# Last tile in two parts, centred down weights, squares on ScalarE, subtractions on GpSimd, and a new order

## The chip, the cores and the metric
The kernel runs on eight cores of one Trainium2 chip, as one program with different data on each core. A core has five engines that run beside one another: TensorE multiplies matrices and writes PSUM, VectorE, ScalarE and GpSimd compute element by element (GpSimd not from PSUM), and SyncE issues transfers. They wait for each other through semaphores. The metric is the device time of the slowest core in microseconds; less is better.

## The reference
The input is a hidden state of 2 sequences of 2,048 tokens by 256 columns, in float32. `ln` is a layer norm without weights, `rms` a root-mean-square norm with weights.

```python
x = hidden
a = ln(x)
a = a + global_latent_attention(rms(a, norm1))   # 16 query heads, 4 key/value heads of 16 columns, causal
a = a + local_attention(rms(a, norm2))           # the same heads, a window of 64 tokens
x = x + ln(a)
z = quantise(ln(x))                              # blocks of 16 columns to FP4 steps, and back
h = silu(z @ quantise(w_gate).T) * (z @ quantise(w_up).T)      # 256 to 704 columns
x = x + ln(quantise(h) @ quantise(w_down).T)                   # 704 to 256 columns
```

Global keys and values come through a latent of 64 columns. Queries and keys are rotated by their position and normalised per head. Rounding to FP4 takes the largest magnitude of each block of 16 columns, divides by it, rounds to one of eight steps and multiplies by the scale again.

## The kernel before, in words
Four cores share a sequence. Each owns two chunks of 256 tokens, that is four tiles of 128 tokens, and a fifth tile, called the halo, which holds the 64 tokens ahead of each chunk. Index 0 to 4 of `xb` (the hidden state) and `x1` (the attention's running sum) are these tiles; the halo is index 1. Fourteen further tiles, `xk`, are the past tokens that the chunks may look at.

The stages, in order of time:

1. *Opening, to about 60 us.* `fold` multiplies the norm weights and a centring matrix into the projection `w1`; `take_w1` (VectorE) and `w1_copy` (ScalarE) bring it from PSUM. `qkv` projects the five own tiles. Per tile, `rotate` (VectorE) and `rot` (GpSimd) rotate, `square`, `lengths` and `root` give the head norms, `unit_q` (VectorE) and `unit_k` (GpSimd) scale, `turn` transposes on TensorE, and `q_copy` and `k_copies` bring the result back. `moments` (VectorE, line 1064) takes the mean and variance of a group of tiles with `bn_stats` and `bn_aggr`. `token_factor` and `residual` (GpSimd, lines 1408 and 1417) make factors from them, and `residual` writes ln(hidden) to `x1`. `kv` projects past tiles, four at a time.
2. *Attention, to about 184 us.* It is cut in 52 bursts. A burst is `scores` (TensorE, line 636), two exponentials of 128 x 1024 (`exps`, ScalarE, line 954) and `sums` (TensorE, line 704), which add weighted values into one PSUM bank, number 6. `take_own`, `take_past` and `take_late` (VectorE) free that bank at the end of each chain of bursts. In between, VectorE and GpSimd round the feed-forward weights in eight pieces of 544 columns: `round_weights` does six steps on VectorE, `scale_weights` three on GpSimd, and `turn_weights` transposes the piece in squares of 32. `wo`, `turn_x1`, `qkv2` and `turn2` carry finished tiles to the second attention.
3. *Second attention and feed-forward, to the end.* Tiles 0 and 1 start while the last global bursts run. A tile goes through `output`, `x2`, `moments0`, `root0`, `x3`, `moments1`, `root1`, `z`, `round_z`, `dequantise_z`, `turn_z`, `gate_up`, `gate`, `hid`, `round_h`, `dequantise_h`, `turn_h`, `hT_copies`, `down`, `moments2`, `root2f` and `y`. Bursts 50 and 51, the window of the fourth tile, stand in the middle of this. `gate_up` of the first two tiles goes in quarters of 352 columns through bank 7; of the last two in halves through two banks each. `root*` is a logarithm and an exponential (lines 1000 and 1002) on ScalarE; its input comes from `fmoments`, lines 1287 and 1288, on VectorE.

`fp4_step` (lines 219 to 233) holds the seven rounding steps on VectorE; the seventh, line 233, is the subtraction that ends an addition of a large number. `fp4_out` (lines 239 to 242) holds the second subtraction and the multiplication by the scale; it runs on GpSimd for the first three tiles and on VectorE for the last.

Each engine takes its steps from a queue in strict order. That order is written by hand in `PLAN`: a table of due times per step, which `planned` sorts for each engine. `SHARED` lists the order in which steps use bank 7, and a step waits until the one ahead of it in that list has been emptied. `BUSY` lists filler matmuls of 128 x 128 whose result nobody reads; 18 entries with 54 matmuls stand in the last 60 us, and each matmul is two instructions in the trace.

SyncE loads all inputs in one list. The feed-forward weights go over memory that held past tiles, so their load waits until all `bn_stats` and own projections are done. It then stores each finished tile.

## Time and profile before
| | |
|---|---|
| median of three runs | 263.41 us (263.38 to 265.19) |
| the profiled execution's own time | 262.19 us |
| its span, slowest core | 260.6 us (cores: 259.8 to 260.6) |
| TensorE busy | 220.9 us, 85% |
| VectorE busy | 179.8 us, 69% |
| ScalarE busy | 148.5 us, 57% |
| GpSimd busy | 95.4 us, 37% |
| mean granted TensorE clock of the cores | 0.962 to 0.977 |
| output store, issue to landing | 2.0 us |

The span runs from the first to the last instruction of one core; the execution's own time is a little more. A busy share is an average over stages with different limits. The granted clock is given in parts of 2.4 GHz, so 0.5 is the lower level, 1.2 GHz. The chain of waits follows the work that ended last back through whatever released it. "issue" in it is time for which the profile shows no wait.

### The profile page before, as it was taken

What the parts mean: (1) busy time and instruction counts of PE and PEld (TensorE: products, weight loads), DVE (VectorE), ACT (ScalarE), POOL (GpSimd) and SP (SyncE); (2) the same over time, 40 slices, a digit from 0 to 9 for tenths busy, and PEclk for the clock granted to TensorE, in tenths of its full rate; (3) what the DMA queues carried; (4) which work ended last, traced back from release to release, by engine and by line L of the source; (5) the groups of instructions that cost most, each with busy time, mean ns of one, the idle gap of its engine ahead of it and who ended that gap; (6) DMA issues with size and microseconds to landing.
All of it is one profiled execution on the core that took longest, in us unless ns stands there. A gap on an engine that the chain in (4) does not pass through costs nothing.

```text
span 260.6 us, 6344 instructions; the slowest of 8 cores (259.8 to 260.6 us)
## 1 busy us (share of the span) xinstructions
PE 220.9 (85%) x2080; PEld 128.8 (49%) x2080; DVE 179.8 (69%) x431; ACT 148.5 (57%) x264; POOL 95.4 (37%) x116
## 2 busy tenths in 40 slices
PE   5979757999967878999999899989869897957992
PEld 5647424655333333565444345344445476745871
DVE  3469568466999998688966253766667676895852
ACT  2176432675757675787888667977453626215320
POOL 3059989542536662252845011122110033044000
PEclk9999975999999999999999999999995999999997
DMA  6999009100000000000000000000000000000010
GB/s 137 276 331 318 13 3 296 46 4 0 3 0 3 0 4 4 3 3 0 3 3 3 3 1 3 0 3 1 3 0 1 4 0 0 3 0 20 4 40 20
DMA packets 4783, 10.11 MB, mean 39 GB/s; under 512 B 464, under 2 KB 2448, under 8 KB 4624
## 3 DMA queue, kind: packets, MB, share of 16 engines
q1 hardware_dynamic: 4336, 9.19, 11.2%
q10 hardware_dynamic: 416, 0.52, 0.8%
q8 instruction: 18, 0.29, 0.5%
q14 instruction: 13, 0.11, 0.2%
HBM read 9.18 MB, written 0.52 MB: 37 GB/s over the span
## 4 chain that ended last, share of the span: by engine, by line
PE 48%; DVE 25%; issue 13%; ACT 9%; POOL 2%; DMA 1%; DVEq 1%; ACTq 0%; POOLq 0%
PE PS L636 15%; PE PS L704 10%; PE PS L854 7%; ACT probs L954 4%; PE PS L592 3%; PE PS L801 2%; DVE ARENA L227 2%; PE PS L571 2%; DVE ARENA L221 2%; DVE SB L1162 2%; PE PS L781 2%; PE PS L539 1%; POOL x L1423 1%; DVE ARENA L230 1%; PE PS L827 1%
## 5 line engine op out<-in xcount | busy, mean ns | idle before, releaser
L954 ACT ACTIVATE probs<-PS 128x1024 f32<-128x1024 f32 (+1 forms) x104 | 97.4, 989 | 36.4 <-PE PS L636 34.4
L704 PE MATMUL PS<-probs,vals 128*32 128x512 f32 (+3 forms) x496 | 55.4, 533 | 5.8 <-DVE SB L1162 3.8
L241 POOL TENSOR_TENSOR ARENA<-ARENA 128x544 f32<-128x544 f32 (+2 forms) x14 | 18.1, 1296 | 47.4 <-DVE ARENA L233 46.3
L539 PE MATMUL PS<-averages 128*128 128x128 f32 x164 | 25.2, 298 | 1.4 <-POOL eps L1398 1.4
L539 PEld LDWEIGHTS PS<-averages 128*128 128x128 f32 x164 | 22.9, 208 | 5.6 <-issue 4.1
L854 PE MATMUL PS<-ffT,ARENA 128*128 128x352 f32 x64 | 22.8, 491 | 3.2 <-DVE ARENA L1339 2.5
L636 PE MATMUL PS<-q,kpast 32*128 32x256 f32 (+1 forms) x384 | 23.0, 360 | 1.7 <-ACT probs L954 1.5
L704 PEld LDWEIGHTS PS<-probs,vals 128*32 128x32 f32 (+1 forms) x496 | 11.1, 107 | 24.4 <-issue 22.4
L636 PEld LDWEIGHTS PS<-q,kpast 32*128 32x128 f32 x384 | 15.9, 184 | 11.8 <-issue 11.5
L636 PE MATMUL PS<-qsel,kpast 32*128 32x256 f32 (+1 forms) x288 | 17.3, 360 | 2.8 <-ACT probs L954 2.7
L636 PEld LDWEIGHTS PS<-qsel,kpast 32*128 32x128 f32 x288 | 12.0, 184 | 12.3 <-issue 12.1
L854 PEld LDWEIGHTS PS<-ffT,ARENA 128*128 128x128 f32 x64 | 11.7, 198 | 10.3 <-issue 6.2
L1017 ACT ACTIVATE ARENA<-PS 128x176 f32<-128x176 f32 (+1 forms) x12 | 4.4, 367 | 20.0 <-PE PS L854 20.0
L242 POOL TENSOR_TENSOR ARENA<-ARENA 128x544 f32<-128x544 f32 (+2 forms) x14 | 15.0, 1074 | 2.0
L233 POOL TENSOR_TENSOR ARENA<-ARENA 128x544 f32<-128x544 f32 x8 | 11.0, 1375 | 12.3 <-DVE ARENA L232 12.3
L227 DVE SCALAR_TENSOR_TENSOR ARENA<-ARENA 128x544 f32<-128x544 f32 (+2 forms) x16 | 13.4, 845 | 1.2
L1337 DVE TENSOR_TENSOR ARENA<-ARENA,PS 128x176 f32<-128x176 f32 (+1 forms) x12 | 4.7, 395 | 10.9 <-ACT ARENA L1021 10.7
L877 PE MATMUL PS<-ffT,ARENA 128*128 128x256 f32 (+1 forms) x48 | 11.9, 389 | 0.4 <-ACT ARENA L1033 0.4
L636 PE MATMUL PS<-packed 64*128 64x256 bf16 (+1 forms) x84 | 7.9, 302 | 5.0 <-ACT probs L954 4.7
L221 DVE TENSOR_REDUCE ARENA<-ARENA 128x34 f32<-128x544 f32 (+2 forms) x16 | 10.8, 682 | 1.8 <-PE PS L592 1.4
L636 PE MATMUL PS<-q,kown 32*128 32x256 f32 (+2 forms) x192 | 11.7, 420 | 0.0
L501 DVE TENSOR_TENSOR rot<-qkv_s,rope 128x320 f32<-128x320 f32 x10 | 6.5, 651 | 7.4 <-ACT qkv_s L971 6.8
(148 smaller groups left out, 376.9 us busy)
## 6 DMA issues: line engine op xcount, KB each, us to landing
ARENA<-in_xkT SPq DMA_DIRECT2D x3, 512.0 KB, 10.8
ARENA<-in_xk SPq DMA_DIRECT2D x3, 512.0 KB, 11.4
ARENA<-in_w_gu SPq DMA_DIRECT2D x1, 1408.0 KB, 6.6
ARENA<-in_w_dn SPq DMA_DIRECT2D x1, 768.0 KB, 8.6
xb<-in_xb SPq DMA_DIRECT2D x1, 640.0 KB, 7.4
out<-xb SPq DMA_DIRECT2D x4, 128.0 KB, 2.0
w<-in_l_wqkv SPq DMA_DIRECT2D x1, 384.0 KB, 11.0
w<-in_g_wq ACTq DMA_DIRECT2D x1, 256.0 KB, 3.9
```

What stands on the lines that cost most here:

```text
L221: return v.tensor_reduce(s[:, 0, 0:nb], blocks(src), AXIS_X, ALU.max, apply_absolute_value=True)
L227: return v.scalar_tensor_tensor(out=blocks(x), in0=blocks(src), scalar=PRED, in1=s[:, 2, 0:nb].unsqueeze(2).to_broadcast([P, nb, FB]), op0 ...
L233: return v.tensor_tensor(x, m, x, ALU.subtract)
L241: return eng.tensor_tensor(x, m, x, ALU.subtract)
L242: return eng.tensor_tensor(blocks(dst), blocks(x), s[:, 1, 0:nb].unsqueeze(2).to_broadcast([P, nb, FB]), ALU.mult)
L539: pe.matmul(PS[:, bank, 0:P], averages[:], averages[:], start=True, stop=True)
L592: last = pe.matmul(PS[:, PAST_BANK, P * j:P * j + P], xkT[:, k, P * (lo + j):P * (lo + j + 1)], w1[:, k, D:QKVC], start=(k == 0), stop=(k ...
L636: mm = lambda dst, lhs, rhs, start, stop=True: pe.matmul(dst, lhs, rhs, start=start, stop=stop, skip_group_check=True)
L704: return pe.matmul(dst, lhs, rhs, start=start, stop=stop, skip_group_check=True)
L854: last = pe.matmul(PS[:, bank, 0:2 * QUARTER], zT[i % 2][:, k, :], wgu[:, k, 2 * QUARTER * q:2 * QUARTER * (q + 1)], start=(k == 0), stop= ...
L877: last = pe.matmul(PS[:, DOWN_BANK[i], 0:D], fhT[i % 2][0:fw, k, :], wdn[0:fw, k, :], start=(k == 0), stop=(k == len(FC) - 1))
L954: act.activation(probs[:, n % PBUFS, 2 * side:2 * side + 2, 0:w], PS[:, b:b + 2, 0:w], ACT.Exp, scale=SCALE).then_inc(exp_done, 1)
```

## The change
It has six parts.

- The fourth tile's hidden product is rounded in two halves of 352 columns. `ROUNDS`, `TURNS` and `DOWNS` list the parts; the first half starts when its gates are done, is scaled on GpSimd, turned and multiplied (chunks 0 and 1 of six); the second half is scaled on VectorE, and its four chunks follow. The last chunk is copied by VectorE (`last_chunk`), the others of that half by one ScalarE copy.
- `centre_down` subtracts from the turned down weights their mean over the output columns. The down product then has mean zero, so the last norm needs no mean.
- In the norms 1 and 2, `moments1` and `moments2` are gone. ScalarE squares and sums the tile (one instruction with an accumulator) ahead of its two root steps; for norm 1 it subtracts the mean of the hidden state, known from the opening, through `neg_mean`. `y` becomes one operation in place of normalise and add.
- The subtraction of line 233 leaves `fp4_step` and joins `fp4_out`: for z and h it moves from VectorE to GpSimd, except in the last part. In `round_weights` it was on GpSimd already.
- `moments` of the opening goes in steps of at most two tiles.
- All due times in `PLAN` are new. `residual` moves behind the past keys on GpSimd, and so does `scale_w2`; `take_w1` goes behind the moments of four tiles; the first key/value product goes ahead of the fifth scores; weight turns move forward; `turn2` of the last tile and the scores of burst 50 go ahead of the gate products that they stood behind. `BUSY` has 6 entries with 30 matmuls, and one filler in `fold` is gone.

```diff
-FP4_STEPS = 7
+FP4_STEPS = 6
 def fp4_out(eng, step, x, m, s, dst, nb):
-    if step == 0:
+    if step < 2:
         return eng.tensor_tensor(x, m, x, ALU.subtract)
...
+ROUNDS = [(i, 0, F) for i in range(FN - 1)] + [(FN - 1, 0, F // 2), (FN - 1, F // 2, F)]
+EARLY = F // 2 // P
+TURNS = [(i, ks) for i in range(FN - 1) for ks in ((0, 1, 2, 3), (4, 5))] + [(FN - 1, tuple(range(EARLY))), (FN - 1, tuple(range(EARLY, len(FC))))]
+DOWNS = [(i, tuple(range(len(FC)))) for i in range(FN - 1)] + TURNS[-2:]
...
-BUSY = [(2, 19), (2, 19), (2, 19), (3, 20), (3, 20), (2, 20), (2, 20), (3, 20), (2, 20), (2, 20), (8, 20), (2, 20), (2, 20), (2, 20),
-        (3, 20), (2, 20), (8, 20), (4, 20)]
+BUSY = [(8, 19), (3, 20), (6, 20), (2, 20), (7, 20), (4, 20)]
...
             def froot(s):
...
+                        if s == 1:
+                            act.wait_ge(f["x3_done"], i + 1)
+                            act.wait_ge(neg_done, 1)
+                            act.wait_ge(w_turned, WCHUNKS)
+                            src, less = xb[:, FTILE[i], :], neg_mean[:, FTILE[i]:FTILE[i] + 1]
+                        else:
+                            act.wait_ge(f["f_mm"], i + 1)
+                            src, less = PS[:, DOWN_BANK[i], 0:D], 0.0
+                        act.activation(squared[s - 1], src, ACT.Square, bias=less, accum_out=var).then_inc(fmv_done[s], 1)
...
+            def centre_down(_):
+                v.wait_ge(w_turned, WCHUNKS)
+                v.tensor_reduce(down_sums[:], wdn, AXIS_X, ALU.add).then_inc(down_summed, 1)
+                v.wait_ge(down_summed, 1)
+                v.scalar_tensor_tensor(out=wdn, in0=down_sums[:].unsqueeze(2).to_broadcast([P, len(FC), D]), scalar=-1.0 / D, in1=wdn,
+                                       op0=ALU.mult, op1=ALU.add).then_inc(down_centred, 1)
...
+            def last_chunk(_):
+                v.wait_ge(f["hT_mm"], len(TURNS))
...
             def y_step(i):
-                after(v, f["final_done"], i - 1)
                 v.wait_ge(frs_done[2], i + 1)
-                normalise(2, i, y[i % 2], PS[:, DOWN_BANK[i], 0:D]).then_inc(f["y_done"], 1)
-                v.wait_ge(f["y_done"], i + 1)
-                v.tensor_tensor(xb[:, FTILE[i], :], xb[:, FTILE[i], :], y[i % 2], ALU.add).then_inc(f["final_done"], 1)
+                v.scalar_tensor_tensor(out=xb[:, FTILE[i], :], in0=PS[:, DOWN_BANK[i], 0:D], scalar=factor[2][:, i:i + 1], in1=xb[:, FTILE[i], :],
+                                       op0=ALU.mult, op1=ALU.add).then_inc(f["final_done"], 1)
...
+                    pool.tensor_scalar(neg_mean[:], mv[:, cols, 0], -1.0, None, ALU.mult).then_inc(neg_done, 1)
```

The parts of `PLAN` that the prediction speaks of, which has some 680 due times (before, then after):

```diff
-    take_w1=(7.35,),
-    moments=(9.55, 21.62, 27.79, 29.84, 33.27),
-    residual=(22.26, 25.24, 26.0, 26.76, 38.16),
-    kv=(38.36, 41.27, 45.48, 54.86),
-    turn_weights=(105.42, 110.05, 113.1, 115.07, 116.53, 124.94, 129.07, 133.89),
+    take_w1=(11.81,),
+    moments=(9.37, 10.6, 12.19, 26.28, 28.59, 30.17, 31.76, 32.99, 35.19, 37.05),
+    residual=(64.22, 67.36, 68.38, 69.41, 78.83),
+    kv=(39.94, 43.38, 47.62, 56.99),
+    turn_weights=(75.25, 80.32, 87.41, 93.6, 111.02, 123.92, 132.11, 138.08),
+    centre_down=(139.01,),
```

## Rows read from the trace of the kernel before

**Rows 1.** The chain that ended last, opening: start us, us, what.

```profile
11.26 5.41 PE PS L571 x16
...
29.86 3.65 POOL x L1423 x3
...
41.90 3.06 PE PS L636 x24
44.95 2.62 PE PS L592 x16
```

**Rows 2.** Timeline of VectorE, opening: start us, us, engine, line, operation, idle before.

```profile
10.02 0.42 DVE L1062 COPY w<-PS 128x256 f32<-128x256 f32 x1 [3.56 <-PE PS L555]
10.66 1.74 DVE L1069 BATCH_NORM_STATS2 stats<-xb 128x6 f32<-128x256 f32 x5 [0.21 <-DMA xb<-in_xb]
12.30 0.43 DVE L1072 BATCH_NORM_AGGREGATE mv<-stats 128x2 f32<-128x6 f32 x5
...
34.44 0.42 DVE L507 TENSOR_TENSOR unit<-rot,inv_q 128x256 f32<-128x256 f32 x1 [4.43 <-POOL rot L1427]
```

**Rows 3.** Busy time by stretch: us, PE, PEld, DVE, ACT, POOL, granted clock, DMA.

```profile
36.00:38.00 2.00, 0.56 (x3) 0.50 (x3) 1.89 (x11) 0.00 (x0) 1.62 (x4) 0.50 0.00 0
...
42.00:46.00 4.00, 4.00 (x29) 2.71 (x28) 3.06 (x5) 0.45 (x1) 3.62 (x5) 0.50 0.99 320
```

**Rows 4.** Timeline of ScalarE, the first and the fifth exponentials.

```profile
23.52 1.94 ACT L954 ACTIVATE probs<-PS 128x1024 f32<-128x1024 f32 x2 [0.80 <-PE PS L636]
...
48.69 1.94 ACT L954 ACTIVATE probs<-PS 128x1024 f32<-128x1024 f32 x2
```

**Rows 5.** Busy time of the steady stretch, same columns as group 3.

```profile
64.00:184.00 120.00, 107.64 (x1308) 52.43 (x1304) 88.77 (x195) 89.22 (x127) 44.98 (x47) 1.00 0.01 2
```

**Rows 6.** Timeline of all engines, 195 to 205 us, gates and second window block.

```profile
195.11 1.42 PE L854 MATMUL PS<-ffT,ARENA 128*128 128x352 f32 x4 [1.88 <-DVE ARENA L1339]
...
198.86 2.68 PE L854 MATMUL PS<-ffT,ARENA 128*128 128x352 f32 x4 [0.42 <-DVE ARENA L1339]
199.12 0.60 DVE L1284 TENSOR_SCALAR kown<-PS,first 128x128 f32<-128x128 f32 x2
...
201.48 1.04 PE L636 MATMUL PS<-packed 64*128 64x256 bf16 x8
...
204.16 1.02 ACT L954 ACTIVATE probs<-PS 128x1024 f32<-128x1024 f32 x1 [1.32 <-PE PS L636]
```

**Rows 7.** Timeline of the end; last, a square with its accumulator read.

```profile
240.78 0.52 DVE L1339 TENSOR_TENSOR ARENA<-ARENA,PS 128x352 f32<-128x352 f32 x1
...
248.97 0.89 DVE L242 TENSOR_TENSOR ARENA<-ARENA 128x704 f32<-128x704 f32 x1
...
252.53 3.02 PE L877 MATMUL PS<-ffT,ARENA 128*128 128x256 f32 x12 [0.37 <-ACT ARENA L1033]
255.66 0.43 DVE L1287 BATCH_NORM_STATS2 ARENA<-PS 128x6 f32<-128x256 f32 x1 [3.18 <-PE PS L877]
...
257.93 0.42 DVE L1360 TENSOR_TENSOR xb<-xb,ARENA 128x256 f32<-128x256 f32 x1
...
154.57 0.42 ACT L959 ACTIVATE unit<-x 128x256 f32<-128x256 f32 x1
154.87 0.20 ACT L959 ACTIVATION_READ_ACCUMULATOR unit<-x 128x1 f32 x1
```

**Rows 8.** Timeline: a VectorE product alone, then one beside GpSimd.

```profile
208.01 0.42 DVE L233 TENSOR_TENSOR ARENA<-ARENA 128x256 f32<-128x256 f32 x1
...
227.99 1.72 POOL L241 TENSOR_TENSOR ARENA<-ARENA 128x704 f32<-128x704 f32 x1 [10.79 <-DVE ARENA L233]
229.85 1.38 POOL L242 TENSOR_TENSOR ARENA<-ARENA 128x704 f32<-128x704 f32 x1
230.10 1.42 DVE L242 TENSOR_TENSOR ARENA<-ARENA 128x256 f32<-128x256 f32 x1
```

**Rows 9.** Timeline of VectorE, its longest idle time ahead of the late takes.

```profile
148.39 0.69 DVE L1175 TENSOR_TENSOR SB<-PS,SB 128x512 f32<-128x512 f32 x1 [4.74 <-PE PS L704]
```

371 lines of the change are left out of this document (199 added, 172 removed).

## The prediction
> **What bounds it now.** I first read the busy shares: no engine is full (TensorE 85%, VectorE 69%), so the chain of waits decides, and it changes hands. The chain's opening shows GpSimd on it: three residual products, 3.65 us, ahead of a rotation sum [rows 1]. The VectorE timeline gives the price: it sat idle for 4.43 us until that sum let the fifth tile's query product go [rows 2]. TensorE meanwhile ran dry, and the granted clock fell to 0.50 from 36 to 46 us [rows 3]; the last opening scores and the first key/value product behind them took 3.06 and 2.62 us at that level [rows 1]. ScalarE's fifth pair of exponentials began only at 48.69, behind the copy and square of that product [rows 4]. From 64 to 184 us TensorE is busy for 107.64 of 120 us, VectorE for 88.77 [rows 5]: a steady part. From 184 us the feed-forward tiles share one PSUM bank and each step waits for three engines; the second window block's scores start at 201.48, behind a gate product that took 2.68 us at the lower clock [rows 6]. The last 17 us are one serial chain: rounding of the last tile, its turn, product, norm, store [rows 7]. The due times in PLAN only set each queue's order; I take no time from them.
>
> **Opening (to the fifth exponentials, 48.69).** A loss first. The copy of w1 stood first on VectorE, at 10.02; now it stands behind the moments of four tiles, which wait for xb, landed at 10.66. Five tiles cost 1.74 + 0.43 us; four are some 1.75, so the copy starts at 12.4, is done at 12.85, and the first projection moves from 11.26 to 12.85: +1.6 us [rows 1, 2]. Of this 0.3 comes back by the first exponentials, because the first root no longer queues behind four copies and squares; but two rotations stand ahead of the first key copies: they start 1.3 us after 23.52 [rows 4]. Then three gains. (a) All five residual products, with the two factor operations ahead of them and the new negated means, move behind the past keys on GpSimd; the 4.43 us wait goes [rows 2]. They pass rotation sums, unit keys, token factors and the scaling of w2, none of which reads x1; the first reader of x1 comes 50 us later, and that distance covers them. (b) Without that hole TensorE should keep its clock: the 3.06 and 2.62 us halve, -2.8 us [rows 1]. (c) The key/value product goes ahead of the fifth scores, so its copy and square run before ScalarE has scores to wait for. These scores ended at 44.95; the exponentials began 3.7 us later, of which 1.3 is already in (b): -2.4 [rows 1, 4]. Sum 1.3 - 4.4 - 2.8 - 2.4 = -8.3. Bounds: -5.5, if another hole lowers the clock; -9.5, if the later w1 copy hides. SyncE's weight loads wait for the last statistics and so start some 3 us earlier, past nothing. Cutting the moments into pairs adds only order.
>
> **46 to 64 us.** Selections, past keys and own sums change places on all four queues. I bound this by 0 and +2 us, one DVE selection pair (1.5 us) late, and take +1.
>
> **64 to 184 us.** Weight rounding is unchanged in count (its third GpSimd step was there already), and no TensorE work leaves. New: eight weight turns move forward between the accumulator takes on VectorE and wait for GpSimd, whose queue now starts with 1.22 x 5 = 6.1 us of residuals (three took 3.65 [rows 1]). If GpSimd is late, the turn holds the take behind it and TensorE's next sum. Bounds 0 and +5; I take +1.5, nearer to nothing, as VectorE has 31 us free here [rows 5]. Centring the down weights is a reduction and a product over 1,536 columns. The 704-column product takes 0.89 us and the 256-column one 0.42 [rows 7, 8]: 0.00105 us a column, so 1.76 each, 3.7 with the waits. It lies in VectorE's idle 4.74 us before 148.39 [rows 9]: nothing. Without that cover it would hold the take for up to 3.7.
>
> **184 to 204 us.** Now unit queries go ahead of the third gate's product, and the second block's scores ahead of the gate product that took 2.68 us. The key copy, at 199.12, came behind a z product and a wait for ScalarE [rows 6]; I put it near 197, the scores at 197.7 instead of 201.48, and their exponentials near 200 instead of 204.16 [rows 6]. -4; bounds -5 and -1.
>
> **204 to 241.3 us.** VectorE loses its subtractions (0.89 us for 704 columns, 0.42 for 256 [rows 7, 8]), the statistics of two norms (0.43 us for the first of two steps [rows 7]) and three of four separate final additions. ScalarE gains a square with its accumulator read each time, 0.42 + 0.20 us, two thirds of it visible [rows 7]; it is half idle here. GpSimd gains the subtractions at 1.72 us for 704 columns [rows 8]. -1; bounds -3 and +2.
> On the shared access: while GpSimd multiplied from 229.85 to 231.23, a 256-column product on VectorE that began at 230.10 took 1.42 us, until just after GpSimd's end; alone one of that size takes 0.42 [rows 8]. The extra GpSimd steps widen that overlap, so I price it at +1.3 in the last chain below. (The Trainium skill, "SBUF — State Buffer", section "Who interferes with whom", says that a VectorE instruction with two SBUF inputs blocks against a GpSimd one that reads SBUF; and "Perfetto Trace Analysis", "Optimizing Scalar/DVE Operations", warns that moving work between the two might not help. These speak against the subtractions; the trace agrees, with the 1.42 us. Taken at its worst, all of GpSimd's last half tile blocking, the end would be 1.3 us later than my sum.)
>
> **After the last hidden product (241.3).** Before: 8.56 us to the tile written at 249.86, 2.67 to the down product at 252.53, 3.02 for its twelve matmuls, then statistics, root and two operations to 258.35: 17.05 [rows 7]. After: half of the rounding is done ahead, but three of its operations may still stand behind. The seven wide operations are 5.5 us whole (five of 0.89, two I put at the 0.52 of the hidden product [rows 7]): 3.3 in half, with 0.08 of fixed cost each; the three left over 1.2, small ones 0.5, one fused final product 0.55, twelve waits of 0.1: 6.8. Four transposes and one copy on each of two engines: 1.8. Eight matmuls: 2.0. Square, two root steps and one fused operation: 2.1, where statistics, root, normalise and add took 2.69. Together 12.7, and 1.3 for the contention: 14.0. -3.0; bounds -4.5 and 0. The store after it is unchanged.
>
> **Clock.** Eighteen fillers become six (54 filler matmuls in the code become 30), nearly all gone between 190 and 213 us. They used TensorE's idle time, so they free nothing. One more fall like that of 198 us costs 1.26 us for a gate product [rows 6] and about 1 for scores: bounds 0 and +2.3, I take +1.
>
> **Sum.** -8.3 + 1 + 1.5 - 4 - 1 - 3 + 1 = -12.8: a span of 247.8 from 260.6. The profiled execution lay 1.6 above its span (262.2), the median of the runs another 1.2 above: 250.6, say **250.5 us**.
>
> **Rivals.** (1) *Given back on VectorE and GpSimd.* The opening gain is real, but weight turns wait for GpSimd as above and the ports collide in the tail: +3.5 in the middle, +3 at the end, so about 257, down to 254 or up to 260. For it: VectorE is 74% busy on average from 64 to 184 us [rows 5], so nearly full where the takes lie close, and a product can grow from 0.42 to 1.42 beside GpSimd [rows 8]. Against it: each turn is ordered late. (2) *No change:* the clock falls in the opening anyway and the rearranged past keys cost what the residuals did, 261 to 266. The 4.43 us wait speaks against it. (3) *Slower: the clock in the tail.* Without fillers TensorE is granted half speed from about 190 us on. Each four-matmul gate product grows by 1.26 [rows 6]; five such and four of eight matmuls make 16, the scores 1.3, the down products on the path 4.9: +22, a median near 272. It decides only if more than half of the tail runs low, some 15 of these 22 us. For it: the clock fell at 196 us even with fillers, after TensorE had stood idle for 1.88 us [rows 6]. Against it: it returned by 204. (4) *All bounds go well:* no contention, no fall, no lateness: 242 to 246. That the change does not do what it says could only be in the norms: they need centred inputs, and cost the same either way.
>
> **Chances.** Forecast case, 246 to 254: 0.60. Rival 1: 0.20. Rival 2: 0.06. Rival 3: 0.07. Rival 4: 0.07. Less than 1% is what a measurement of this kernel cannot tell from nothing. Faster: 0.60 + 0.20 + 0.07 = 0.87; same 0.06; slower 0.07. Range 245 to 257.5: it leaves out most of rival 4, the upper quarter of rival 1, and rivals 2 and 3, under 2 in 10.
>
> **What would show it.** Right: first projection near 12.9, fifth exponentials near 40.5, no 0.50 in the clock from 36 to 46, exponentials of the second block 12 us earlier than 204, and 14 us from the last hidden product to the last addition. Wrong: VectorE waiting for GpSimd ahead of weight turns, small VectorE products of over 1 us beside GpSimd in the tail, or a clock of 0.5 over several stretches after 190 us.

## The result and the profile after

The changed kernel takes 254.31 us (253.64 to 255.06), the kernel before 263.47 us in the same session: ratio 0.964, 95% interval 0.961 to 0.967. The forecast was 250.5 us. The gain is real, but 9.2 us of the 12.9 that I had summed up; between the profiled executions it is 7.8 us of 12.8 (span 260.6 to 252.8). The times below leave out executions in which one die ran at a lower clock than the other; where the profile is of such a one, y_late_fill and all_and_more are read from six cores (the other two stood at a granted clock of 0.81 from about 17 to 178 us), residual_early from all eight.

From the page of the changed kernel (slowest core):

```profile
span 252.8 us, 6246 instructions; the slowest of 8 cores (249.9 to 252.8 us)
PE 213.8 (85%) x2030; PEld 122.0 (48%) x2030; DVE 176.4 (70%) x414; ACT 152.2 (60%) x279; POOL 106.4 (42%) x126
PEclk9959999999999999999999999999999999799998
```

TensorE lost 7 us of work (fillers above all), GpSimd gained 11, VectorE lost only 3.4. The hole of the clock at 36 to 46 us is gone; there is a new one in slice 3 and one in slice 35. The cores differ, 249.9 to 252.8 us; in the profiled execution before they lay within 0.8 us, in other executions of that kernel 2.0 to 4.2 us apart.

Timeline of the opening, changed kernel, slowest core: start in us, length in us, engine, line, operation; in brackets the idle time before it and who ended it. First VectorE, then TensorE, then three of ScalarE's pairs of exponentials: the first, the fifth, and the first of the second window block.

```profile
10.65 0.75 DVE L1118 BATCH_NORM_STATS2 stats<-xb 128x6 f32<-128x256 f32 x2 [4.72 <-DMA xb<-in_xb]
...
12.53 0.42 DVE L1109 COPY w<-PS 128x256 f32<-128x256 f32 x1
...
13.21 9.43 PE L590 MATMUL PS<-w,ARENA 128*128 128x384 f32 x20 [2.77 <-DVE w L1109]
...
28.61 1.92 ACT L982 ACTIVATE probs<-PS 128x1024 f32<-128x1024 f32 x2
...
45.86 1.94 ACT L982 ACTIVATE probs<-PS 128x1024 f32<-128x1024 f32 x2 [0.61 <-PE PS L655]
...
195.49 1.94 ACT L982 ACTIVATE probs<-PS 128x1024 f32<-128x1024 f32 x2
```

Busy time by stretch, same core (columns as in rows 3: PE, PEld, DVE, ACT, POOL, granted clock, DMA):

```profile
12.00:18.00 6.00, 4.79 (x8) 2.70 (x9) 2.77 (x11) 0.95 (x2) 2.50 (x5) 0.50 1.01 326
...
36.00:38.00 2.00, 2.00 (x32) 0.96 (x26) 1.47 (x6) 1.01 (x3) 1.41 (x3) 1.00 0.00 0
42.00:46.00 4.00, 4.00 (x47) 3.28 (x44) 3.51 (x7) 1.34 (x4) 1.41 (x2) 1.00 0.96 293
...
64.00:184.00 120.00, 107.16 (x1293) 52.67 (x1286) 90.41 (x191) 90.17 (x132) 53.58 (x56) 1.00 0.01 2
216.00:220.00 4.00, 3.57 (x10) 2.75 (x9) 2.08 (x6) 0.23 (x1) 1.94 (x2) 0.59 0.00 0
```

Against [rows 2] the copy of w1 begins 2.5 us later, behind the moments that waited for xb. TensorE stands idle for 2.77 us, its clock falls to 0.50, and twenty products take 9.43 us where they took 6.69 on every core before. The same shows on all four cores on which TensorE idled there for 1.86 to 2.83 us (8.14 to 9.73 us for the products); on the other four it idled for at most 1.70 us, and the products took 6.69. Against [rows 3] the two later stretches are at full clock. Against [rows 4] the first exponentials are 5.1 us later and the fifth 2.8 us earlier; against [rows 6] the second block's are 8.7 us earlier. The steady part [rows 5] kept its TensorE time; GpSimd's 8.6 us more in it cost nothing.

From here on one table does most of the work. It gives, as the median over the cores of one profiled run, the start of the first exponentials, and then the lengths of four stretches, each from start to start: A to the first product of past tiles, B from it to the last exponentials, C from them to the second multiplication of the last hidden product, D from it to the last addition. Then come C+D from the quickest to the slowest core, and the time, with its ratio to the kernel before.

| kernel | first exp. | A | B | C | D | C+D, cores | time, us | ratio (interval) |
|---|---|---|---|---|---|---|---|---|
| before | 23.3 | 21.3 | 163.1 | 32.7 | 17.2 | 49.8 to 51.5 | 263.5 | 1 |
| after | 26.5 | 13.4 | 157.6 | 36.0 | 14.6 | 50.2 to 52.0 | 254.3 | 0.964 (0.961 to 0.967) |
| before_residual_late | 24.0 | 15.6 | 163.2 | 34.2 | 17.2 | 49.7 to 51.4 | 259.7 | 0.984 (0.981 to 0.986) |
| residual_early | 26.5 | 22.5 | 156.7 | 36.2 | 14.8 | 50.2 to 52.0 | 264.9, one execution | no interval |
| w1_first | 26.0 | 13.4 | 157.6 | 35.8 | 14.6 | 49.9 to 50.7 | 252.9 | 0.958 (0.954 to 0.963) |
| w1_fillers | 27.0 | 13.4 | 157.4 | 36.5 | 14.9 | 50.1 to 51.8 | 256.3 | 0.970 (0.964 to 0.976) |
| open_order | 29.2 | 12.4 | 157.3 | 36.1 | 14.7 | 50.3 to 52.1 | 255.4 | 0.967 (0.964 to 0.970) |
| y_late | 26.0 | 13.4 | 157.5 | 35.2 | 14.6 | 49.6 to 51.4 | 253.4, 253.8 | 0.960 (0.954 to 0.966) |
| sub_v | 26.4 | 13.4 | 157.5 | 37.3 | 15.4 | 51.6 to 53.0 | 255.0 | 0.966 (0.962 to 0.970) |
| y_late_sub_v | 25.9 | 13.4 | 157.3 | 36.7 | 14.8 | 50.8 to 52.3 | 254.4 | 0.965 (0.961 to 0.968) |
| z_first | 26.3 | 13.4 | 157.4 | 34.6 | 15.4 | 48.3 to 51.4 | 253.8 | 0.960 (0.957 to 0.962) |
| y_late_fill | 26.1 | 13.4 | 157.6 | 34.9 | 14.6 | 49.4 to 49.5 | 252.7, 253.1, 256.2 | 0.963 (0.956 to 0.969) |
| all_moves | 25.5 | 13.4 | 157.9 | 32.9 | 15.2 | 48.0 to 48.1 | 250.1 | 0.948 (0.947 to 0.950) |
| all_and_more | 25.3 | 12.6 | 157.5 | 32.9 | 14.3 | 47.2 | 247.5, 247.5 | 0.938, worked out from two executions |

So the change gained 7.9 us in A, 5.5 in B and 2.5 in D, and gave back 3.2 ahead of A and 3.3 in C. B and C have to be read together, as the change moves work from one to the other: a gate product that stood ahead of the last scores now stands behind them, so that 44 gate matmuls start after the last exponentials where there were 40. B + C fell by 2.2 us, from 195.8 to 193.6.

### The profile page after: what moved, and what is told of

Read it like the earlier page. It is cut to its first block, busy times and chain, and to the rows that moved or that the text cites. A ratio compares the mean times of both kernels' runs of the same rounds, so it can differ in the third digit from the quotient of the medians.

```text
span 252.8 us, 6246 instructions; the slowest of 8 cores (249.9 to 252.8 us)
## 1 busy us (share of the span) xinstructions
PE 213.8 (85%) x2030; PEld 122.0 (48%) x2030; DVE 176.4 (70%) x414; ACT 152.2 (60%) x279; POOL 106.4 (42%) x126
## 4 chain that ended last, share of the span: by engine, by line
PE 51%; issue 13%; DVE 12%; ACT 12%; POOL 6%; DMA 3%; SPq 1%; ACTq 1%; DVEq 1%; POOLq 0%
PE PS L655 16%; PE PS L723 11%; PE PS L904 5%; PE PS L873 5%; ACT probs L982 5%; PE PS L590 3%; DMA xb<-in_xb 3%; PE PS L820 2%; POOL ARENA L237 2%; PE PS L800 2%; PE PS L611 2%; PE PS L846 2%; POOL x L1486 2%; ACT ARENA L1041 1%; DVE SH L1212 1%
## 5 line engine op out<-in xcount | busy, mean ns | idle before, releaser
L982 ACT ACTIVATE probs<-PS 128x1024 f32<-128x1024 f32 (+1 forms) x104 | 97.3, 987 | 32.9 <-PE PS L655 32.4
L237 POOL TENSOR_TENSOR ARENA<-ARENA 128x544 f32<-128x544 f32 (+3 forms) x30 | 38.1, 1269 | 48.3 <-DVE ARENA L229 46.0
L655 PEld LDWEIGHTS PS<-q,kpast 32*128 32x128 f32 x384 | 16.0, 184 | 12.1 <-issue 11.9
L655 PEld LDWEIGHTS PS<-qsel,kpast 32*128 32x128 f32 x288 | 12.0, 184 | 14.3 <-issue 14.2
L559 PE MATMUL PS<-averages 128*128 128x128 f32 x114 | 16.5, 298 | 1.4 <-POOL eps L1460 1.4
L238 POOL TENSOR_TENSOR ARENA<-ARENA 128x544 f32<-128x544 f32 (+3 forms) x15 | 16.6, 1108 | 2.1
L559 PEld LDWEIGHTS PS<-averages 128*128 128x128 f32 x114 | 15.4, 211 | 2.8 <-issue 2.2
L904 PE MATMUL PS<-ffT,ARENA 128*128 128x256 f32 (+1 forms) x48 | 13.8, 436 | 2.3 <-ACT ARENA L1080 2.3
L225 DVE SCALAR_TENSOR_TENSOR ARENA<-ARENA 128x544 f32<-128x544 f32 (+3 forms) x17 | 13.6, 799 | 0.9
L219 DVE TENSOR_REDUCE ARENA<-ARENA 128x34 f32<-128x544 f32 (+3 forms) x17 | 11.0, 645 | 3.1 <-PE PS L611 2.3
L904 PEld LDWEIGHTS PS<-ffT,ARENA 128*128 128x128 f32 (+1 forms) x48 | 9.5, 213 | 5.6 <-issue 4.3
L1060 ACT ACTIVATE ARENA<-PS 128x176 f32<-128x176 f32 (+1 forms) x12 | 4.4, 363 | 12.7 <-PE PS L873 12.7
L1541 POOL TENSOR_SCALAR small<-small 128x1 f32<-128x1 f32 x5 | 1.0, 204 | 26.0 <-ACT unit L987 25.9
L590 PE MATMUL PS<-w,ARENA 128*128 128x384 f32 x20 | 9.4, 644 | 2.8 <-DVE w L1109 2.8
L1547 POOL TENSOR_TENSOR rot<-rot,rot_s 128x320 f32<-128x320 f32 x5 | 4.3, 862 | 16.6 <-DVE rot_s L522 16.6
L519 DVE TENSOR_TENSOR rot<-qkv_s,rope 128x320 f32<-128x320 f32 x10 | 4.9, 490 | 7.7 <-ACT qkv_s L935 4.1
## 6 DMA issues: line engine op xcount, KB each, us to landing
w<-in_l_wqkv SPq DMA_DIRECT2D x1, 384.0 KB, 12.4
```

The costliest lines, as they stand in the source:

```text
L219: return v.tensor_reduce(s[:, 0, 0:nb], blocks(src), AXIS_X, ALU.max, apply_absolute_value=True)
L225: return v.scalar_tensor_tensor(out=blocks(x), in0=blocks(src), scalar=PRED, in1=s[:, 2, 0:nb].unsqueeze(2).to_broadcast([P, nb, FB]), op0 ...
L237: return eng.tensor_tensor(x, m, x, ALU.subtract)
L238: return eng.tensor_tensor(blocks(dst), blocks(x), s[:, 1, 0:nb].unsqueeze(2).to_broadcast([P, nb, FB]), ALU.mult)
L559: pe.matmul(PS[:, bank, 0:P], averages[:], averages[:], start=True, stop=True)
L590: last = pe.matmul(PS[:, QKV_BANK[i], 0:QKVC], xbT[:, i, k, :], w1[:, k, :], start=(k == 0), stop=(k == DC - 1))
```

## The experiments

### The opening

**before_residual_late**: the kernel before with GpSimd's residual products late, nothing else.

```
-    residual=(22.26, 25.24, 26.0, 26.76, 38.16),
+    residual=(61.8, 62.0, 62.1, 62.2, 74.0),
```

> The kernel before the change with one part of it alone: GpSimd's five residual normalisations at 62 to 74 us of the written order instead of 22 to 38. It tells what that part of the forecast (8.3 us earlier at the fifth burst, 44.9 to 36.6 for the first product of past tiles) was worth by itself. Theory: the part is worth what was forecast and more, and the changed kernel lost some of it again by its later first projections: here the first exponentials stay near 23.5, the first product of past tiles comes 6 to 9 us before 44.9, and the time falls by 4 to 8 us from 263.4. Rival (removing the stall alone gains little, other steps of the old order hold the opening): the product comes less than 3 us earlier and the time falls by under 3.

259.7 us, 3.8 to 4.3 less than the kernel before. A fell from 21.3 to 15.6, and the first product of past tiles came 3.9 to 5.8 us earlier by core, between the two expectations. It began at 40.7 on the core shown, and from 36 to 46 us the clock held:

```profile
36.00:38.00 2.00, 1.48 (x19) 0.86 (x17) 1.81 (x10) 1.50 (x4) 1.84 (x3) 1.00 0.41 107
42.00:46.00 4.00, 4.00 (x39) 2.07 (x45) 2.84 (x6) 3.07 (x5) 2.49 (x4) 1.00 0.64 206
```

This is the reading of [rows 1 to 3] by experiment: the wait for GpSimd and the clock behind it cost 5.7 us. The time fell by less. The median core began its first exponentials 0.7 us later, and C is 1.5 us longer on it, though C+D has the same quickest and slowest cores as before. Every core now has a fall of the clock to 0.50 between 74 and 82 us, where the kernel before shows none; as B is 163.2 us for 163.1, no cost of it can be read.

**residual_early**: the changed kernel with the residual products back where they were.

```
-    residual=(64.22, 67.36, 68.38, 69.41, 78.83),
+    residual=(23.5, 25.2, 25.3, 25.4, 38.5),
```

> The changed kernel with GpSimd's five residual normalisations back at 23.5 to 38.5 us of the written order, where the kernel before had them (in it, three of them held GpSimd for 3.65 us at 29.86, and a wait of 4.43 us on VectorE stood at 34.44). Theory: late residuals are worth 2.5 to 4.5 us, so this kernel's fifth burst comes 2.5 to 4.5 us later than 45.86, the 0.50 clock between 36 and 46 us is back, and the time rises by 2 to 4.5 us. Rival: their place was worth nothing because the opening is paced by the first projections now; fifth burst and time within 1 us.

Worse than both expected: A is 22.5 instead of 13.4, and the time is 264.9 us (264.1 in the profiled execution), slower than the kernel before. All cores show the clock at 0.50 for 7 to 17 us between 33 and 54 us. The late residuals are the part of the change that the rest stands on; in the new order they are worth some 9 us in A, where alone they gave 5.7.

**w1_first** and **w1_fillers** part the delay of the first projections from their clock.

```
-    take_w1=(11.81,),
+    take_w1=(9.0,),
```

> The changed kernel with one step moved: VectorE copies its half of the centred first weights before the moments of the first tiles instead of behind two pairs of them. Theory (the opening was lost at this copy): in the changed kernel's profile the copy started at 12.53 us behind moments, TensorE idled 2.77 us ahead of the first projections, which then took 9.43 us at half clock (6.69 before the change). With the copy in front the projections should start near 11.0 to 11.4 and take 6.7 to 7.2 us, the first exponentials come 3.5 to 5 us earlier than 28.61, the fifth burst's 2 to 4 us earlier than 45.86, and the time falls by 2 to 4 us from 254.3. Rival (the window up to the fifth burst is set by VectorE's other steps, which only queue elsewhere): projections and first exponentials come earlier, but the fifth burst stays within 0.7 us and the time within 1 us.

```
                 if i == 0:
-                    keep_busy(2, 4)
+                    keep_busy(18, 4)
```

> The changed kernel with 18 filler products in place of 2 ahead of the first projections, so that TensorE is busy through the 2.77 us that it idled; VectorE's late copy stays. It takes apart delay and clock. If the clock that fell to 0.50 at 12 to 18 us is what cost most, the first projections start near 13.2 as they did and take 6.7 to 7.2 us instead of 9.43, the first exponentials come about 2.5 us earlier than 28.61 and the time falls by 1 to 2.5 us. If the delay of the copy is what counts, the time stays within 0.7 us.

The projections took 6.69 us on every core in w1_first and 6.62 in w1_fillers: the fall of the clock came from the idle time ahead of them. With the copy first the time is 252.9, 1.4 us better than the changed kernel, with intervals that overlap a little (0.954 to 0.963, 0.961 to 0.967). With fillers it is 256.3, 2 us more, but its wide interval (0.964 to 0.976) overlaps too; there the fillers themselves put the projections off to 13.8 to 15.6 us. So the clock theory fell in the form that fillers can buy the loss back. The fifth exponentials of w1_first came at 42.1 to 43.6 us, 2.3 to 3.8 before the 45.86 of the slowest core, as expected; the time still missed its 2 to 4 us, perhaps because only half of the cores had lost by the clock. On six cores its projections began at 12.1 to 12.7, held by TensorE's own folding and centring products. On the core below they began at 10.28, as early as before the change, and the first exponentials still came at 24.85, 14.6 us later, where before it was 12.3 [rows 1, 4]:

```profile
10.28 6.69 PE L590 MATMUL PS<-w,ARENA 128*128 128x384 f32 x20
...
23.78 0.31 ACT L944 ACTIVATE inv_q<-ms_q,small 128x20 f32<-128x20 f32 x1 [2.97 <-DVE ms_q L1135]
...
24.85 1.92 ACT L982 ACTIVATE probs<-PS 128x1024 f32<-128x1024 f32 x2
```

ScalarE's exponentials stand behind two roots, and these behind length sums that VectorE makes only after the key copies. On this core over 2 us of the late first exponentials are this order, not the copy of w1.

**open_order** tried to mend it, on top of w1_first.

```
-    lengths=(16.05, 18.17, 18.67, 23.65, 24.16),
+    lengths=(16.05, 18.17, 18.67, 21.9, 21.91),
-    turn=(19.35, 20.89, 25.07, ...), q_copy=(20.43, 21.8, 27.43, ...), k_copies=(22.4, 23.03, 27.97, ...)
+    turn=(19.35, 20.89, 21.6, ...),  q_copy=(20.43, 21.8, 25.3, ...),  k_copies=(22.4, 23.03, 24.66, ...)
-    scores=(21.65, 28.67, ...)
+    scores=(21.65, 26.4, ...)
```

> The kernel w1_first with four more steps moved in the opening: VectorE's two last length sums ahead of the third tile's unit queries, where it idled 0.88 us; the third tile's turn ahead of the first scores on TensorE, its copies ahead of the first exponentials on ScalarE and of the last rotation on VectorE, and the second burst's scores ahead of the first sums. In w1_first every core has 13.4 us from the first exponentials to the first product of past tiles, because the third tile's copy stood behind the first exponentials. Theory: the second burst follows the first at once, the stretch falls to 9.5 to 12 us, and the time by 1.5 to 4 us from 252.9. Rival: the stretch is set by the moments of the past tiles on VectorE and by the fourth and fifth tiles, and stays over 12.8; time within 1 us.

A fell only to 12.4, the first exponentials came at 29.2, and the time is 255.4 us, 2.5 more than w1_first. Timeline of TensorE, core 0:

```profile
22.46 0.87 PE L599 MATMUL PS<-first,unit 128*128 128x128 f32 x3 [2.16 <-DVE kown L1145]
23.12 3.11 PE L559 MATMUL PS<-averages 128*128 128x128 f32 x16
26.17 0.61 PE L655 MATMUL PS<-packed 64*128 64x256 bf16 x8
```

The third turn now waits for 2.16 us with the fillers behind it, so they no longer fill: they run after the hole, 3.11 us for what takes 1.95, and the scores wait for them. A filler has to stand ahead of the wait that it covers.

### The rounding of z, and VectorE beside GpSimd

In the changed kernel VectorE's first result addition stood in the middle of the last z rounding:

```profile
216.58 4.71 PE L904 MATMUL PS<-ffT,ARENA 128*128 128x256 f32 x12 [0.43 <-ACT ARENA L1080]
...
222.66 0.48 DVE L1417 SCALAR_TENSOR_TENSOR xb<-PS,ARENA,xb 128x256 f32<-128x256 f32 x1 [4.56 <-ACT ARENA L1045]
```

It waited 4.56 us for the root behind a down product, which partly ran at the lower clock (4.71 us for 3.02), and the rounding, and so the last z tile's turn, stood behind it.

**y_late** moves it behind.

```
-    y=(216.93, 233.15, 237.97, 242.99),
+    y=(219.0, 233.15, 237.97, 242.99),
```

> The changed kernel with VectorE's addition of the first feed-forward tile's result moved from the middle of the last z rounding to behind that rounding's multiplication. Theory: in the changed kernel's profile VectorE stood 4.56 us idle (218.10 to 222.66) at this addition with the rounding, the multiplication and so the turn of the last z tile queued behind it; moved, the turn of the last z tile comes 3 to 4 us earlier, the last hidden product ends near 232.5 to 233.5 instead of 236.11, and the time falls by 2.5 to 4 us. Rival (another wait takes its place: ScalarE's gates or TensorE's down product at half clock set the same date): the last hidden product moves by under 1 us and the time by under 1 us.

253.4 and 253.8 us; C fell by 0.9, nearer to the rival's number. Yet the wait did go. Timeline of VectorE and GpSimd, slowest core:

```profile
217.41 0.42 DVE L225 SCALAR_TENSOR_TENSOR ARENA<-ARENA 128x256 f32<-128x256 f32 x1
217.94 1.57 DVE L228 TENSOR_SCALAR ARENA<-ARENA 128x256 uint32<-128x256 uint32 x1
219.61 1.70 DVE L229 TENSOR_SCALAR ARENA<-ARENA 128x256 f32<-128x256 f32 x1
221.49 2.02 DVE L237 TENSOR_TENSOR ARENA<-ARENA 128x256 f32<-128x256 f32 x2 [0.17 <-DVE ARENA L229]
...
217.64 3.53 POOL L237 TENSOR_TENSOR ARENA<-ARENA 128x704 f32<-128x704 f32 x2 [9.89 <-DVE ARENA L229]
221.31 1.39 POOL L238 TENSOR_TENSOR ARENA<-ARENA 128x704 f32<-128x704 f32 x1
```

Two steps of 0.28 took 1.57 and 1.70 us. The first ends at 219.51, just behind the middle of GpSimd's two subtractions, where the second of them begins; the second ends at 221.31, just behind GpSimd's end at 221.17; the pair of subtractions behind them, 0.95 alone, took 2.02. What the wait had cost, the overlap now cost.

**sub_v** and **y_late_sub_v** put the first subtraction of each z and hidden rounding back on VectorE, in the changed kernel and in y_late.

```
                 else:
-                    ins.then_inc(done, 1)
+                    chain.link(ins)
+                    v.tensor_tensor(cut(x), cut(m), cut(x), ALU.subtract).then_inc(done, 1)
 ...
-            for step in range(2):
-                fp4_out(eng, step, x, m, s, dst, nb).then_inc(sub, 1)
-                eng.wait_ge(sub, 2 * (n % (count - 1)) + step + 1)
+            fp4_out(eng, 1, x, m, s, dst, nb).then_inc(sub, 1)
+            eng.wait_ge(sub, n % (count - 1) + 1)
```

> The changed kernel with the first of the two subtractions of each rounding of z and of the hidden values back on VectorE; GpSimd keeps the second one and the multiplication (the weights' roundings stay as changed). In the changed kernel GpSimd's two subtractions of a hidden tile take 3.50 us in one piece, and beside them VectorE's 22-column step took 1.39 us where the same form beside nothing takes 0.2 to 0.3, a 256-column step 1.37 against 0.29. Theory (what moving the subtraction to GpSimd saves on VectorE comes back as slower VectorE steps): from the last exponential to the last hidden product 36.0 us becomes 35 to 36, and the time stays within 1 us of 254.3. Rival (the move is a plain gain of VectorE time, some 0.9 us per hidden tile and 0.4 per z tile that follow the last exponential): that stretch grows by 1.5 to 3 us and the time by as much.

> The kernel y_late (VectorE's first result addition behind the last z rounding) with the first subtraction of the z and hidden roundings back on VectorE. In y_late the wait of 2.9 to 4.6 us was gone, but the four VectorE steps of the z rounding then stood beside GpSimd's two subtractions (3.54 us) and took 1.58, 1.71 and 2.01 us (two) where they take 0.28, 0.4 and 0.95 otherwise, so that the last z tile was turned only 0.7 us earlier. Theory (it is this overlap): with one subtraction less on GpSimd the overlap is 1.7 us shorter, the stretch from the last exponential to the last z copy falls from 25.7 to 24 to 24.8 us, and the time from y_late's 253.4 to 252 to 253. Rival (those steps are slow for another reason, so the added VectorE work counts in full): the stretch grows by 0.5 to 1.5 us.

In the stretch both rivals come closer than my theory: C grew by 1.3 and 1.5 us. The times are 255.0, which is within the 1 us of the theory (the interval overlaps that of the changed kernel), and 254.4, about 0.8 more than y_late, also with overlapping intervals. The profile of y_late_sub_v, core 2, suggests why:

```profile
218.33 1.57 DVE L228 TENSOR_SCALAR ARENA<-ARENA 128x256 uint32<-128x256 uint32 x1
220.01 1.42 DVE L229 TENSOR_SCALAR ARENA<-ARENA 128x256 f32<-128x256 f32 x1
...
218.04 1.72 POOL L237 TENSOR_TENSOR ARENA<-ARENA 128x704 f32<-128x704 f32 x1 [12.26 <-DVE ARENA L1377]
219.90 1.38 POOL L238 TENSOR_TENSOR ARENA<-ARENA 128x704 f32<-128x704 f32 x1
```

The overlap is there as before. Each of these VectorE steps ends just behind the one GpSimd instruction that it met, so what counts is how many such steps meet one, not how long GpSimd's whole queue is. One subtraction less on GpSimd spares one meeting, and VectorE pays 0.89 us for it on every 704-column tile. (The Trainium skill, "SBUF — State Buffer", section "Who interferes with whom", calls the pair of ports that the two engines share an exclusive lock for a whole instruction, which one-input steps in their fast mode also ask for; the trace agrees, with 1.57 against 0.28 us.)

**z_first** lets the steps miss GpSimd instead of making GpSimd shorter.

```
-    round_z: ..., 214.31, 215.4, 216.49, 217.43, 217.9;   dequantise_zv=(218.34,)
+    round_z: ..., 212.14, 212.15, 212.16, 212.17, 212.18; dequantise_zv=(212.19,)
```

> The kernel y_late with VectorE's last five steps of the last z rounding and its subtractions and multiplication put together ahead of the second hidden tile's last three rounding steps. In y_late those z steps ran beside GpSimd's subtractions: two of them, begun while a GpSimd instruction ran, ended only when it did (1.58 and 1.71 us where 0.28 is their length). Theory: ahead of GpSimd's start they take 0.2 to 0.4 us each, the last z tile is ready near 216.8 instead of 222.1, the wait is then for the second half of the third tile's gate product (TensorE, to 220.0), the stretch from the last exponential to the last z copy falls from 25.7 to 23 to 24.5 us, and the time by 1.5 to 3 us from y_late's 253.4. Rival: VectorE's sum of work after 213 us sets the end, so the last hidden product moves by less than 0.7 us.

Core 2, VectorE and GpSimd:

```profile
213.68 0.29 DVE L228 TENSOR_SCALAR ARENA<-ARENA 128x256 uint32<-128x256 uint32 x1
214.08 0.29 DVE L229 TENSOR_SCALAR ARENA<-ARENA 128x256 f32<-128x256 f32 x1
214.55 0.95 DVE L237 TENSOR_TENSOR ARENA<-ARENA 128x256 f32<-128x256 f32 x2 [0.17 <-DVE ARENA L229]
...
218.24 3.50 POOL L237 TENSOR_TENSOR ARENA<-ARENA 128x704 f32<-128x704 f32 x2 [12.21 <-DVE ARENA L229]
```

The steps are back at their own length, and on this core and two others the stretch from the last exponentials to the last z copy is 24.3 to 24.6 us, at the upper edge of what was expected, and C is 32.9 to 33.1 (35.2 in y_late). D, though, grew from 14.6 to 15.4, which leaves 1.2 us on these cores. And the time did not follow: 253.8. On cores 0, 1 and 4 the clock stood at 0.50 from 202 to 208 us or longer and again from 216, on 3 and 6 at the second place only, and on the slowest C+D was 51.4 as ever.

### The clock of the tail

**y_late_fill** puts fillers ahead of two waits of TensorE.

```
-    busy=(189.269, 213.309, ...)                  BUSY = [(8, 19), (3, 20), ...]
+    busy=(189.269, 201.91, 211.88, 213.309, ...)  BUSY = [(8, 19), (4, 20), (7, 20), (3, 20), ...]
```

> The kernel y_late with filler products of TensorE in its two idle stretches between the last exponential and the last down products (4 ahead of the wait at 200 us, 7 ahead of the one at 211 us). In y_late's profile every core shows a granted clock of 0.50 in 202 to 208 or in 212 to 219 us, the slowest core (51.4 us from the last exponential to the last addition, the quick ones 49.7) in both. Theory: with these stretches filled the falls at 202 to 208 and at 212 to 219 go from most cores, that time is 48.5 to 49.7 us on them, and the time falls by 0.7 to 2 us. Rival (the clock falls whatever one puts there, or falls elsewhere): falls on as many cores, time within 0.7 us of y_late's.

Busy time by stretch, y_late's slowest core:

```profile
202.00:208.00 6.00, 4.73 (x12) 3.01 (x13) 4.06 (x9) 1.28 (x4) 4.80 (x4) 0.60 0.00 1
214.00:220.00 6.00, 4.78 (x18) 3.76 (x18) 5.67 (x11) 1.28 (x4) 2.22 (x2) 0.73 0.00 0
```

With the fillers none of the six cores shows a fall between 20 and 246 us, and their C+D lies within 49.4 to 49.5 (49.6 to 51.4 in y_late). Two executions, 252.7 and 253.1 us, are 0.7 below those of y_late, the lower edge of the expectation; the third took 256.2, and the interval (0.956 to 0.969) holds y_late's 0.960. So a gain in time is not shown by this run alone.

**all_moves**: w1_first, z_first, the fillers, and the early half of the last hidden tile ahead. In the changed kernel that half came to nothing:

```profile
240.65 3.02 PE L904 MATMUL PS<-ffT,ARENA 128*128 128x256 f32 x12 [1.04 <-ACT ARENA L1080]
245.38 0.63 PE L892 MATMUL PS<-first,ARENA 128*128 128x128 f32 x4 [1.34 <-ACT ARENA L1072]
245.85 3.04 PE L904 MATMUL PS<-ffT,ARENA 128*128 128x256 f32 x12
...
243.77 0.38 ACT L1041 ACTIVATE ARENA<-PS 128x256 f32<-128x256 f32 x1 [3.26 <-PE PS L904]
244.87 0.37 ACT L1072 COPY ARENA<-PS 128x256 f32<-128x256 f32 x1
```

The early half's copy (244.87) stands behind the third norm's square and root, which wait for the third down product; the late half's turn waits for the copy, and all twelve products run together at the end.

```
-    turn_h=(..., 236.81, 238.37), hT_copies=(..., 237.87, 239.46)
+    turn_h=(..., 234.3895, 238.37), hT_copies=(..., 236.5, 239.46)
```

> The moves of w1_first, z_first and y_late_fill together, and one more: the early half of the last hidden tile is turned ahead of the third down product, and its copies stand ahead of the third root on ScalarE, which in the changed kernel held them until 244.87 us with the other half's turn queued behind (1.34 us idle on TensorE) and all 12 down products after it. Theory: the stretch from the last hidden product to the last addition falls from 14.6 to 13 to 13.8 us, the other moves add as measured, time 248.5 to 251. Rival: the down products are bound by the late half's rounding, which ends when it did; the last stretch stays over 14.2 and the time is no better than that of z_first less 0.7.

250.1 us, ratio 0.948: 5% better than the kernel before and 1.7% better than the changed one, with intervals far apart. Slowest core:

```profile
202.00:208.00 6.00, 4.60 (x23) 3.29 (x22) 4.78 (x11) 1.28 (x4) 4.79 (x4) 1.00 0.00 1
214.00:220.00 6.00, 5.57 (x24) 3.83 (x23) 4.91 (x13) 1.50 (x6) 0.34 (x1) 1.00 0.01 3
```

C+D is 48.0 to 48.1 on all eight cores: with the clock held, what z_first gained reaches the slowest one. B + C is 190.8 us, 5.0 less than before the change. One expectation missed: D is 15.2 instead of 13 to 13.8 (z_first alone already had 15.4). The early half's four products did go ahead, but the late half's copies, like the early one's before, stood behind the third root. TensorE:

```profile
240.16 0.66 PE L892 MATMUL PS<-first,ARENA 128*128 128x128 f32 x4
240.65 1.03 PE L904 MATMUL PS<-ffT,ARENA 128*128 128x256 f32 x4
242.41 2.16 PE L904 MATMUL PS<-ffT,ARENA 128*128 128x256 f32 x8 [0.73 <-DVE ARENA L1412]
```

**all_and_more** moves them too, and does the opening again with the fillers in the right place.

```
-    hT_copies=(..., 236.5, 239.46), last_chunk=(239.48,)
+    hT_copies=(..., 236.5, 236.6),  last_chunk=(237.9,)
+    (the moves of open_order)
             def turn(i):
+                if i == 2:
+                    keep_busy(8, 6)
 ...
                     if n == 0:
-                        keep_busy(8, 6)
                         pe.wait_ge(masks_in, 16)
```

> The kernel all_moves with two more groups of moves, in stretches that lie far apart. At the end: ScalarE's copy of the late half and VectorE's copy of its last chunk stand ahead of the third root and the third addition, behind which they stood in all_moves (the copy began at 241.41 us where its turn was done at 240.8, TensorE idle 0.73 us). In the opening: the moves of open_order, but with the eight filler products that stood between the third turn and the first scores put ahead of the third turn, into TensorE's idle time; in open_order they stood behind a wait of 2.16 us, took 3.11 us at half clock for 1.95, and the first exponentials came at 27.6 to 29.8 us in place of 24.9 to 26.3. Theory: from the last hidden product to the last addition 15.15 us become 14.3 to 14.7; the first exponentials come at 24.5 to 26.3 and the first product of past tiles 11 to 12.6 us behind them (13.4 in all_moves); time 247.8 to 249.6 from 250.1. Rival for the opening: what it gains comes out as waits further on, as the open_order stretch up to the first product of past tiles did; that product stays within 0.7 us of all_moves and only the end's 0.5 to 0.8 us are won.

247.5 us in two executions, 0.3 below the expected range, against 263.4 to 265.0 for the kernel before on the same chip: 6% less. D is 14.3, A is 12.6, both at the edge of what was expected; the first exponentials, at 24.9 to 26.5, did not come earlier. TensorE in the opening, core 4: the fillers take their 1.95 us again.

```profile
20.52 1.95 PE L559 MATMUL PS<-averages 128*128 128x128 f32 x16
22.84 0.52 PE L601 MATMUL PS<-first,unit 128*128 128x128 f32 x3 [0.37 <-DVE kown L1145]
```

## Why the prediction was right and where it was wrong

By its own terms, each measured between the slowest core before and the slowest after (the mark at 184 us is the pair of exponentials ahead of the second window block's first, at 183.96 and 180.54 us):

| term | forecast | measured |
|---|---|---|
| opening, to the fifth exponentials | -8.3 (-9.5 to -5.5) | -2.8 |
| 46 to 184 us | +2.5 (0 to +7) | -0.6 |
| 184 to 204 us | -4 (-5 to -1) | -5.3 |
| 204 us to the last hidden product | -1 (-3 to +2) | +3.5 |
| from it to the last addition | -3.0 (-4.5 to 0) | -2.4 |
| clock | +1 (0 to +2.3) | inside the others |

**Direction and range held; the likeliest case did not quite.** I had put that case at 246 to 254 us, and 254.3 is just above it, at the lower edge of rival 1. The reading of the chain that carried the forecast, GpSimd's residuals ahead of a rotation sum, was right: undone, it costs more than the whole change gains; done alone, it gives 4 us of time and 5.7 in A, where my terms (a) and (b) had 7.2. Part of the agreement is luck. Of the span I forecast 12.8 us and 7.8 came, an error of 5.0. The time missed by only 3.8, because I had added 1.2 us between the profiled execution and the median, and this time the two agree (254.36 and 254.31).

**The opening failed, by the step on the first projections.** I had moved them from 11.26 to 12.85 and called that +1.6, of which 0.3 would come back. Two things were missing. I priced TensorE's wait as time alone, though [rows 3] had just shown what a hole does to its clock: on the slowest core the 2.77 us of idle time cost another 2.74 in the products. And I took the rest of the new order for a gain of 0.3 us at the first exponentials; on the core of w1_first whose projections began at 10.28 it was a loss of 2.3. The gains (a) to (c), 9.6 us together in my sum, came out as 7.9, the shortening of the way from the first to the fifth exponentials (25.17 to 17.25) as of A. The first exponentials paid 3.2 (median) to 5.1 us (slowest core) back. In the median of the cores the fifth exponentials came 4.9 us earlier, also short of the 5.5 that bounded the term.

**184 to 204 us** went better than the sum, by 1.3 us, and the steady part cost nothing: of the eight weight turns only the last waited for GpSimd, 0.8 us on every core. That half of rival 1 has next to no support. But part of the 5.3 us is no gain. The gate product that I let the scores pass left the first stretch in my sum and entered no other. TensorE around the last scores, before (core 4), then after (core 0):

```profile
204.45 1.35 PE L854 MATMUL PS<-ffT,ARENA 128*128 128x352 f32 x4
206.46 0.39 PE L636 MATMUL PS<-packed 64*128 64x256 bf16 x4 [0.66 <-ACT probs L954]
...
197.83 0.39 PE L655 MATMUL PS<-packed 64*128 64x256 bf16 x4
...
200.22 1.42 PE L873 MATMUL PS<-ffT,ARENA 128*128 128x352 f32 x4 [0.41 <-DVE ARENA L1397]
```

**204 us to the last hidden product failed by its sign.** From the second block's first exponentials on, 48 gate matmuls ran where 44 had; how much of the +3.5 that is was not tried. Taken together, the two terms were to give 5 us and gave 1.8. For the rest I had added up what each engine would win and lose, and put no wait in. The step not looked at was the place of the first result addition in VectorE's order, in the middle of the last z rounding. Moved away, its wait of 4.56 us turned into the overlap with GpSimd: this half of rival 1, ports that collide in the tail, is what the runs showed, and z_first showed that it is a matter of order. The clock was the third part. C+D of y_late lay between 49.6 and 51.4 by core; with fillers it was 49.4 to 49.5 on the six cores read. With order and clock both mended, in all_moves, the 5 us of B + C are there.

**The last chain** came near in size (2.4 us of 3.0) for the wrong reason. I let the early half's products run ahead; they ran with the late half's. VectorE's rounding was done at 243.45, 7.3 us behind the last hidden product where I had 6.8, and TensorE waited 1.34 us for ScalarE's copy; the contention that I had priced at 1.3 there is one step of 0.74 for 0.34 and one of 0.57 for 0.18. The new norm gave more than I had: 1.75 us from its square to the end of the last addition, where I had 2.1 (2.69 before).

**Rival 3** did not come: the clock of the tail fell on every core, but for 3 to 10 us, and in y_late, where fillers part it from the rest, it cost 0.2 to 2 us, not 22. My term of +1 was fair. What I had not seen is that it parts the cores, and the time is that of the slowest. It did so before the change too: the fall came at 196 to 203 us on five cores and at 231 to 234 us on the other three, and I had read only one.

**The signs** that I had named came in part: the first projection at 13.2 us for 12.9 and no 0.50 from 36 to 46 us, but the fifth exponentials at 45.9 for 40.5 and the second block's 8.7 us earlier for 12. Of the signs of being wrong, small VectorE steps of over 1 us beside GpSimd did come.

What stays open: the halves, the centred weights and the squares on ScalarE were not tried alone, so the 2.5 us of D are theirs and the order's together. Which step gives B its 5.5 us, and how much of it is only work moved to C, was not tried; before_residual_late shows only that the residuals do not. Nor was sub_v tried on top of z_first, where no z step meets GpSimd, and a small fall of the clock at 74 to 78 us was left. Some cores of w1_first, sub_v, y_late_sub_v and all_moves have it, and before_residual_late on all cores; in all_moves B is 158.3 to 158.7 us on the cores with it and 157.5 to 157.6 on the others.

## What to carry to other kernels

In an order written by hand, look at every step that waits for another engine and ask what stands behind it in its own queue: a result addition in the middle of a rounding, a copy behind a root and a filler behind the wait that it was to cover cost more here than any instruction that was added. Put VectorE's short dependent steps where GpSimd is silent before giving GpSimd less to do. And when all cores must finish, judge a move by the slowest core: z_first gained 2 us of C on three cores and nothing in the time, until the clock was held on all eight.

## What the runs showed of the hardware

Whether a VectorE step is held beside GpSimd depended here on its form, not on its size. In the changed kernel, beside GpSimd's subtractions of 3.50 us:

```profile
231.19 3.50 POOL L237 TENSOR_TENSOR ARENA<-ARENA 128x704 f32<-128x704 f32 x2 [8.21 <-DVE ARENA L229]
...
232.01 0.52 DVE L1397 TENSOR_TENSOR ARENA<-ARENA,PS 128x352 f32<-128x352 f32 x1
232.70 0.52 DVE L219 TENSOR_REDUCE ARENA<-ARENA 128x22 f32<-128x352 f32 x1 [0.17 <-DVE ARENA L1397]
233.33 1.39 DVE L221 TENSOR_SCALAR ARENA<-ARENA 128x22 f32<-128x22 f32 x1
```

A product with one operand in PSUM and a reduction take 0.52 us; a scalar step of 22 columns lasts until GpSimd is done (one of 44 columns, alone at 213.54, took 0.18). The traces of after, y_late, y_late_sub_v, z_first and all_moves, all cores from 190 us on, agree. A 704-column reduction takes 0.89 us, alone or begun while a GpSimd instruction runs; a 352-column product with a PSUM operand (0.52) and the statistics of 256 columns (0.43) keep their length too. A scalar step of 256 columns takes 0.29 us alone and 1.37 to 1.71 when begun beside GpSimd; a 256-column operation with both operands in SBUF takes 0.42 and 1.49. In the prediction I had taken the collision for a matter of wide products and priced it at 1.3 us once.
